# Decoder layer (Mamba, cross-attention, mixture of experts): routing in the attention loop, experts in fixed regions, output scattered per tile

## The chip, the cores and the metric

The kernel runs on one core of one Trainium2 chip. The metric is the device time of one execution in microseconds (us), the median of three runs. Engines are named as in the profile: PE (TensorE matmul), PEld (its weight load), DVE (VectorE), ACT (ScalarE), POOL (GpSimd), SP (the queue that issues most DMAs).

## The reference, cut to what matters

```python
x = layernorm(x + mamba(x))                        # x: 16 batches x 256 tokens x 128
x = layernorm(x + cross_attention(x, ctx))         # 16 heads, 1601 keys per batch
# experts: E = 8, hidden 512, one expert per token
logits = x @ router_w + router_b
top1 = argmax(softmax(logits))
for i in range(8):
    a, g = split(x @ w1[i] + b1[i])
    y = (a * sigmoid(g)) @ w2[i] + b2[i]
    out = out + where(top1 == i, y, 0)
x = layernorm(x + out)
```

## The kernel before, in words

Each of the three stages is one program block with its own instruction list per engine; a stage begins when every engine has ended the one before. All order is written out by hand, with semaphores between the engines. `X` holds all 4096 tokens in SBUF as 32 tiles of 128.

**Mamba stage.** It also loads what the experts need later (the first weights `w1`, the router's weight) and fills `x_slots`, a table in DRAM of 39 x 128 rows of 512 B, with zeros (4 DMAs, lines 257 and 258).

**Attention stage.** A hardware loop over the 16 batches. An iteration has 52 steps, 4 groups of 4 heads by 13 tiles of keys. A step has two score matmuls (L1328), their exponentials on ACT (L1416), `attend` (L1297), and some of the next groups' `unit` matmuls (L1285), whose row maxima DVE reduces (L1465) through three buffers. At chosen steps (table `ROUNDS`) stands a "bank round": a small piece of PE work into the bank `ps_x` that ACT or DVE drains. Round `x` (step 6) transposes the next batch's tokens, `ctx` (from step 8) its keys; `turn` and `logit` (steps 33 and 38) transpose the normalised tokens of the batch before and multiply them with the router's weight; DVE copies the 16 logits of each row to a table. POOL, in its own order: copy of the next batch's tokens `xs` (L1137), split of its keys (L1150, L1153), split of queries and keys, then for each group `spread_q` (L1171) and `spread_v` (L1181), the last of which waits for the last `attend` of the batch, and so runs when PE is in the next iteration. PE's round `x` waits for `xs_ready`, and its round `ctx` for `keys2_ready`.

**Experts stage.** Logits of the last two tiles; then DVE finds for all tokens the expert, the place in it and the slot (about 25 instructions), with two PE matmuls that count (L1716, L1717). POOL scatters the 32 tiles of `X` to `x_slots` by slot (L1693), while DVE splits `w1` in two parts (L1887, L1890). Then come 39 tiles of 128 slots: SP loads `xt`, PE transposes (L1729), `up` (L1738, L1741), `turn_act` (L1750), `down` (L1759, L1761), with ACT (L1793, L1797, L1801) and DVE (L1895, L1899, L1904) between them, software-pipelined over two tiles. SP stores each `yt` in `y_slots`. When all are stored, POOL gathers 32 tiles back in token order (L1698), DVE adds `X` and normalises in 8 groups of 4 tiles, and SP writes the output.

```python
            for t in range(NT):
                pool.indirect_dma_start(x_slots[:, :], bass.IndirectOffsetOnAxis(ap=slot[:, t:t + 1], axis=0),
                                        X[:, PAD + t, :], None).then_inc(S["scattered"], 16)
            for k in range(UT):
                pool.wait_ge(y_out[k], 16 * (TE // UT + 1))
            for t in range(NT):
                pool.indirect_dma_start(Y[:, t, :], None, y_slots[:, :],
                                        bass.IndirectOffsetOnAxis(ap=slot[:, t:t + 1], axis=0)).then_inc(gathered[t // GT], 16)
```

Of the kernel before, what the change touches and what calls it, by code (L numbers as in the profile page):

```python
# [4 lines left out]
F32 = mybir.dt.float32  # L5
F32R = mybir.dt.float32r
I32 = mybir.dt.int32
# [4 lines left out]
P = 128  # L12
# [7 lines left out]
TE = NT + E - 1  # L20
BC1, BC2 = E * 2 * HID // P, E * D // P
# [3 lines left out]
def build_program(nc, a, out):  # L25

    with ExitStack() as ctx:
# [11 lines left out]
        pre.logits = sb("router_logits", [P, PAD + NT, E])  # L39
        pre.x_slots = nc.dram_tensor("x_slots", (TE * P, D), F32, kind="Internal").ap()  # L40
        for name in ("weights_in", "router_in", "slots_zeroed"):
            pre.sems[name] = ctx.enter_context(nc.semaphore(name))
# [23 lines left out]
def newton(dve, out, v, r, t1, t2, step, base):  # L66
# [8 lines left out]
    dve.wait_ge(step, base + 4)  # L75

# [7 lines left out]
def mamba_stage(nc, a, X, ident, ones, pre):  # L84
# [20 lines left out]
    with ExitStack() as ctx:  # L105
# [87 lines left out]
        zero = sb("zero", [P, TE, D // 4])  # L193
# [19 lines left out]
        def _(sp):  # L213
# [42 lines left out]
            v = pre.x_slots.rearrange("(p t) (q c) -> p t q c", p=P, q=4)  # L256
            for q in range(4):
                sp.dma_start(v[:, :, q, :], zero[:, :, :]).then_inc(pre.sems["slots_zeroed"], 16)

            sp.wait_ge(pre.sems["slots_zeroed"], 64)  # L260
# [3 lines left out]
        def _(pool):  # L264
# [13 lines left out]
            pool.memset(zero[:, :, :], 0.0).then_inc(S["zero_ready"], 1)  # L278
# [619 lines left out]
def in_turn(eng, pairs, pair):  # L898
# [5 lines left out]
    for j in range(pairs - 3, pairs):  # L904
# [23 lines left out]
          18: ("k", 3), 20: ("v", 0), 21: ("v", 1), 22: ("max", 2), 24: ("v", 2), 25: ("v", 3), 28: ("norm", 1), 33: ("turn", 0),  # L928
          35: ("max", 3), 38: ("logit", 0), 43: ("norm", 2), 48: ("max", 4)}
# [8 lines left out]
def round_of(b, kind, n):  # L938
# [7 lines left out]
              "turn": 256, "logit": 128}  # L946
# [22 lines left out]
def attention_stage(nc, a, X, ident, pre):  # L969
# [3 lines left out]
    with ExitStack() as ctx:  # L973
# [3 lines left out]
        def pb(name, shape):  # L977
# [51 lines left out]
                 "xs_ready parts_ready qblk_ready v_ready keys_in o_copied o_rec ln_steps lnv_done r_ready").split()  # L1029
# [32 lines left out]
        def _(sp):  # L1062
# [29 lines left out]
            load_keys(0)  # L1092
            sp.wait_ge(S["keys2_ready"], 4)
# [28 lines left out]
        def _(pool):  # L1122
            pool.memset(own[:, :, :], 0.0).then_inc(S["own_done"], 1)
            pool.wait_ge(S["own_done"], 1)
            for part in range(3):
# [6 lines left out]
                pool.wait_ge(S["own_done"], 3 + 2 * part)  # L1132
            pool.wait_ge(S["small_done"], 1)
# [59 lines left out]
            with pool.Fori(0, NB) as b:  # L1193
# [8 lines left out]
                for g in range(G4):  # L1202
                    if g == 1:
# [3 lines left out]
                        copy_x(b - 1, b * 2 + 3)  # L1207
                    pool.wait_ge(stack_in[g], b * 64 + 128)
# [3 lines left out]
                    spread_v(g, b * (4 * KT) + KT * (g + 5))  # L1212

        @block.tensor
        def _(pe):
# [5 lines left out]
            def bank_round(kind, n, rounds, b):  # L1221
# [209 lines left out]
        def _(dve):  # L1431
# [38 lines left out]
            def drain(kind, n, rounds, b):  # L1470

                if kind not in ("max", "norm", "out", "logit"):
                    return
# [86 lines left out]
UT = 3  # L1560
# [402 lines left out]
```

## Time and profile before

| | |
|---|---|
| median of 3 runs | 2463.59 us (2451.07 to 2470.03) |
| the profiled execution: its own time, its span | 2450.74 us, 2447.9 us |
| mean granted TensorE clock | 0.895 of full speed |
| stages in the profiled span | mamba 0 to 518, attention 518 to 2143, experts 2143 to 2448 us |
| busy | PE 83%, DVE 73%, ACT 54%, POOL 35% |

A group of the profile gives a source line, the engine, the tile written and the tile read, the count, the busy time and the mean of one, then the idle time of the engine just before them with what ended it. "Releaser" is the instruction whose semaphore ended a wait.

### The profile page before, as it was taken

The numbers are of one execution on the slowest core, as the hardware profiler recorded it, in microseconds if no ns is written. First come the engines' busy times: TensorE is split into PE (matmuls) and PEld (weight loads), VectorE is DVE, ScalarE is ACT, GpSimd is POOL, SyncE is SP. The second block draws the span as 40 slices with busy tenths as digits, with TensorE's granted clock in tenths as the row PEclk, the third lists the DMA queues.
The fourth block names the chain that finished last, engine by engine and source line by source line (L and its number), as shares of the span: only waits on it lengthen the run. The fifth ranks groups of instructions, "written<-read, shape, count | busy, mean of one in ns | idle before, by whom it ended". The sixth has DMA issues, their size and how long they took to land. (4 is left out here: it accounts for less than half of the span.)

```text
span 2447.9 us, 48720 instructions
## 1 busy us (share of the span) xinstructions
PE 2026.0 (83%) x13818; PEld 1395.2 (57%) x13819; DVE 1774.8 (73%) x3589; ACT 1313.5 (54%) x2625; POOL 860.1 (35%) x1296
## 2 busy tenths in 40 slices
PE   3656666549999999999999999999999999909991
PEld 2545554446666666666666666666666666605660
DVE  6999999967776777777777667767676676742225
ACT  3444444423666666666666666666666665602231
POOL 3555555633333323223323333233232322450004
PEclk8787887867999999999999999999999999957995
DMA  6000000011211202112112112021111120220102
GB/s 151 1 1 0 0 0 1 0 40 35 49 31 25 43 20 48 41 22 49 31 32 46 34 25 43 20 49 31 32 38 36 31 43 20 48 68 26 30 28 74
DMA packets 93277, 82.22 MB, mean 34 GB/s; under 512 B 61349, under 2 KB 83502, under 8 KB 93102
## 3 DMA queue, kind: packets, MB, share of 16 engines
q1 hardware_dynamic: 91054, 75.35, 14.1%
q0 software_dynamic: 2048, 4.20, 0.6%
q8 instruction: 152, 2.49, 0.4%
q14 instruction: 23, 0.19, 0.0%
HBM read 21.37 MB, written 9.31 MB: 13 GB/s over the span
## 5 line engine op out<-in xcount | busy, mean ns | idle before, releaser
L1465 DVE TENSOR_REDUCE mx<-ps_m 128x1 f32<-128x400 f32 (+1 forms) x2093 | 1077.4, 567 | 429.1 <-PE ps_m L1285 428.0
L1416 ACT ACTIVATE pT<-ps_s 128x512 f32<-128x512 f32 (+1 forms) x1664 | 868.2, 601 | 405.5 <-PE ps_s L1328 367.5
L1285 PE MATMUL ps_m<-stack,qblk 96*128 96x400 f32 (+1 forms) x2093 | 778.1, 381 | 9.2 <-issue 4.5
L1328 PE MATMUL ps_s<-qblk,stack 97*128 97x512 f32 (+1 forms) x1664 | 711.4, 428 | 60.0 <-issue 47.4
L1285 PEld LDWEIGHTS ps_m<-stack,qblk 96*128 96x128 f32 x2093 | 406.1, 197 | 195.2 <-DVE mx L1465 141.5
L1297 PE MATMUL ps_o<-pT,V 128*32 128x256 f32 (+1 forms) x6672 | 463.0, 397 | 0.0
L1328 PEld LDWEIGHTS ps_s<-qblk,stack 97*128 97x128 f32 (+1 forms) x1664 | 320.3, 192 | 187.8 <-ACT pT L1416 64.5
L1171 POOL TENSOR_TENSOR qblk<-stack,own 96x1024 fp32r<-96x1024 f32 x68 | 128.7, 1893 | 577.2 <-DMA stack<-parts 443.2
L1297 PEld LDWEIGHTS ps_o<-pT,V 128*32 128x32 f32 (+1 forms) x6672 | 178.3, 112 | 171.4 <-ACT pT L1416 59.5
L1164 POOL TENSOR_TENSOR parts<-kq,unit_col 128x1601 fp32r<-128x1601 f32 (+1 forms) x32 | 55.4, 1731 | 460.3 <-ACT kq L1368 459.1
L1181 POOL TENSOR_TENSOR V<-vn,bv 128x32 f32<-128x32 f32 (+1 forms) x884 | 188.1, 250 | 32.3 <-PE ps_o L1297 24.7
L294 POOL TENSOR_TENSOR dB<-du,b_sb 128x1024 f32<-128x1024 f32 x56 | 173.4, 3096 | 73.4 <-ACT b_sb L492 64.5
L365 PE MATMUL ps_y<-hC,ident 128*128 128x256 f32 x512 | 165.5, 485 | 10.7 <-DVE y L694 5.6
L772 DVE TENSOR_TENSOR_SCAN h<-dA,dB 128x1024 f32<-128x1024 f32 x64 | 172.1, 2689 | 0.8 <-ACT dA L499 0.7
L365 PEld LDWEIGHTS ps_y<-hC,ident 128*128 128x128 f32 x512 | 124.1, 251 | 37.9 <-DVE y L694 7.3
L304 POOL TENSOR_TENSOR hC<-h,c_sb 128x1024 f32<-128x1024 f32 x32 | 85.2, 2664 | 145.7 <-DVE h L772 87.8
L358 PE MATMUL ps_c<-bc,pick 128*128 128x256 f32 x256 | 53.0, 337 | 93.7 <-DVE hC L781 85.7
L499 ACT ACTIVATE dA<-delta,a_neg 128x255 f32<-128x255 f32 x256 | 108.5, 498 | 23.1 <-DVE h L772 16.7
L1899 DVE TENSOR_TENSOR act_<-sg,e_ps_h 128x512 f32<-128x512 f32 x39 | 26.8, 687 | 108.9 <-ACT sg L1797 108.9
L1698 POOL DMA_INDIRECT Y<-y_slots,slot x32 | 30.5, 952 | 202.8 <-DMA y_slots<-yt 193.4
L358 PEld LDWEIGHTS ps_c<-bc,pick 128*128 128x128 f32 x256 | 41.6, 226 | 103.7 <-DVE hC L781 94.1
L492 ACT ACTIVATE b_sb<-ps_b 128x1024 f32<-128x1024 f32 x64 | 64.8, 1013 | 45.8 <-PE ps_b L358 45.8
(286 smaller groups left out, 2076.5 us busy)
## 6 DMA issues: line engine op xcount, KB each, us to landing
stack<-parts SPq DMA_DIRECT2D x136, 232.1 KB, 3.6
stack<-parts SPq DMA_DIRECT2D x68, 200.1 KB, 2.7
keys<-in_ctx_dram SPq DMA_DIRECT2D x18, 384.0 KB
w<-in_L_ffn_w_dram SPq DMA_DIRECT2D x8, 512.0 KB, 7.5
xt<-x_slots SPq DMA_DIRECT2D x42, 64.0 KB, 1.8
x_slots<-zero SPq DMA_DIRECT2D x4, 624.0 KB, 11.3
y_slots<-yt SPq DMA_DIRECT2D x39, 64.0 KB, 1.5
stack<-parts SPq DMA_DIRECT2D x68, 32.0 KB, 2.5
```

Source lines behind the costliest of these rows:

```text
L294: pool.tensor_tensor(out=dB[:, c % 2, :, :], in0=du[:, :].unsqueeze(1).to_broadcast([P, CH, L]), in1=b_sb[:, c % 2, :, :], op=ALU.mult).th ...
L358: last = pe.matmul(ps[:, n, :], pick[:, c * CH + n, :], bc[:, par, s, :], start=True, stop=True)
L365: last = pe.matmul(ps_y[:, 0:L], ident[:, :], hC[:, hc_buf(c), n, :], start=(c == 0 and n == 0), stop=(c == NCH - 1 and n == CH - 1))
L499: last = act.activation(dA[:, c % 2, n, 1:], delta[:, 1:], ACT.Exp, scale=a_neg[:, k:k + 1])
L772: dve.tensor_tensor_scan(flat(h[:, c % 2, :, :]), flat(dA[:, c % 2, :, :]), flat(dB[:, c % 2, :, :]), 0.0, ALU.mult, ALU.add).then_inc(S[" ...
L1171: pool.tensor_tensor(out=qblk[0:SR, g, :, :], in0=stack[0:SR, g, LK:].bitcast(F32).unsqueeze(1).to_broadcast([SR, HG, L]), in1=own[:, :, : ...
L1181: pool.tensor_tensor(out=V[0:p, t, heads, 0:DK], in0=vn[0:p, t, cols].rearrange("p (h d) -> p h d", d=DK), in1=b_v[0:p], op=ALU.add).then_ ...
L1285: pe.matmul(ps_m[:, m_buf(w), 0:cols], qblk[0:SR, g, head, P * tile:P * tile + P], stack[0:SR, g, k0:k0 + cols], start=True, stop=True).th ...
L1297: last = pe.matmul(ps_o[32 * h:32 * h + 32, g % 2, :], V[0:r, kt, HG * g + h, :], pT[0:r, s % (2 * PAIRED), h, :], start=(kt == 0), stop=( ...
L1328: pe.matmul(ps_s[0:r, half % 3, :, :], stack[0:SR + 1, g, P * kt:P * kt + r], qblk[0:SR + 1, g, 2 * i:2 * i + 2, :], start=True, stop=True ...
L1416: act.activation(pT[0:r, step % (2 * PAIRED), 2 * i:2 * i + 2, :], ps_s[0:r, half % 3, :, :], ACT.Exp, scale=DK ** -0.5).then_inc(S["exps" ...
L1465: dve.reduce_max(mx[:, par, u // 4, quarter:quarter + 1], ps_m[:, m_buf(w), 0:QUARTER[quarter][1]], AX.X).then_inc(S["reduced"], 1)
```

## The change

Each expert gets a fixed region of 4096 slots in `x_slots` (32,768 rows and 256 spare ones), and a second table `ids` holds for each slot the number of its token, or a number out of bounds. The mamba stage fills both: 32 DMAs of zeros, 512 KB each in rows of 4 KB, and one of ids.

In the attention loop DVE adds the router's bias in place of the copy of the logits, chooses the expert (steps 35 to 39, one instruction each), and after a new round `rank` on PE (step 44, two matmuls of 16 columns) computes the position and the slot (5 instructions there, 3 in steps 45 to 47, 3 in step 48). `turn` and `logit` move to steps 32 and 34, `max 3` to 36. At the end of its iteration POOL sends the two tiles of the batch before: two scatters of rows, two of ids, and waits until they have landed. In the first iteration they go to the spare rows.

The experts stage routes only the last batch, and computes a table of the tile's place. ACT makes the first part of `w1`, DVE the second. A tile's `x` stays in SBUF (6 buffers); DVE adds it to `y`, takes the moments, and every third tile normalises three; ACT computes their roots, with its table switched before and after; POOL scatters three tiles straight to the output by the ids, out-of-bounds rows left out. `y_slots`, the gather and the final normalisation loop are gone.

```diff
@@ attention_stage, POOL, in the loop over batches
                         copy_x(b - 1, b * 2 + 3)
+                        pool.tensor_tensor(out=pre.xsc[:, :, :], in0=xs[:, :, :], in1=unit_col[:, 0:1].unsqueeze(2).to_broadcast([P, 2, D]),
+                                           op=ALU.mult).then_inc(S["xsc_ready"], 1)
...
                     spread_v(g, b * (4 * KT) + KT * (g + 5))
+                pool.wait_ge(pre.sems["routed"], b * ROUTE + 9)
+                pool.wait_ge(S["xsc_ready"], b + 1)
+                pool.sem_inc(S["sending"], 1)
+                send_rows(pool, pre)
+                pool.wait_ge(pre.sems["scattered"], b * SENT + SENT)
+                pool.sem_inc(pre.sems["sent"], 1)
+def send_rows(pool, pre):
+    for t in range(2):
+        at = bass.IndirectOffsetOnAxis(ap=pre.slot[:, t:t + 1], axis=0)
+        pool.indirect_dma_start(pre.x_slots[:, :], at, pre.xsc[:, t, :], None).then_inc(pre.sems["scattered"], 16)
+        pool.indirect_dma_start(pre.ids[:, :], at, pre.token_i[:, t:t + 1], None).then_inc(pre.sems["scattered"], 16)
@@ attention_stage, PE
+                elif kind == "rank":
+                    pe.wait_ge(pre.sems["routed"], b * ROUTE + 5)
+                    for t, m in enumerate((pre.tri, pre.allone)):
+                        last = pe.matmul(bank[:, 2 * E * t:2 * E * t + 2 * E], m[:, :], pre.oh[:, :, :].rearrange("p t e -> p (t e)"),
+                                         start=True, stop=True)
@@ attention_stage, DVE
-                    dve.tensor_copy(pre.logits[:, bass.ds(b * 2, 2), :], ps_x[:, 0:2 * E].rearrange("p (t e) -> p t e", e=E)).then_inc(S["bank_free"], 1)
+                    dve.tensor_tensor(out=pre.lg[:, :, :], in0=ps_x[:, 0:2 * E].rearrange("p (t e) -> p t e", e=E),
+                                      in1=pre.br[:, :].unsqueeze(1).to_broadcast([P, 2, E]), op=ALU.add).then_inc(S["bank_free"], 1)
@@ experts_stage, ACT
+            for e in range(E):
+                act.activation(w1_hi[:, e, :], w1_lo[:, e, :].bitcast(F32), ACT.Copy).then_inc(S["w_hi"], 1)
+            def root(g):
+                act.preload_act_table_set("natural_log_exp_and_others")
+                act.wait_ge(S["ve_ready"], g + 1)
+                act.activation(lnv[:, :], ve[:, :], ACT.Ln).then_inc(S["lnv_done"], 1)
+                act.wait_ge(S["lnv_done"], g + 1)
+                act.activation(rr[:, 0, :], lnv[:, :], ACT.Exp, scale=-0.5).then_inc(S["r_ready"], 1)
+                    if m % UT == 2:
+                        root(i * (BODY // UT) + m // UT)
+                        act.preload_act_table(ACT.Sigmoid)
@@ experts_stage, DVE
-                dve.tensor_copy(yt[:, k, :], ps_y[:, 0:D]).then_inc(S["y_sb"], 1)
+                dve.tensor_tensor(out=z[:, k, :], in0=ps_y[:, 0:D], in1=xt[:, k, :], op=ALU.add).then_inc(S["y_sb"], 1)
+                dve.wait_ge(S["y_sb"], n + 1)
+                dve.bn_stats(stt[:, k % UT, :], z[:, k, :]).then_inc(S["moments"], 1)
@@ experts_stage, POOL: both loops over NT are gone, and
+            for g in range(TE // UT):
+                pool.wait_ge(S["z_done"], g + 2)
+                for n in range(UT * g, UT * g + UT):
+                    pool.wait_ge(id_in[n % XB], 16 * (n // XB + 1))
+                    pool.indirect_dma_start(rows_out, bass.IndirectOffsetOnAxis(ap=idt[:, n:n + 1], axis=0), zn[:, n % XB, :], None,
+                                            bounds_check=NB * L - 1, oob_is_err=False).then_inc(z_out[n % XB], 16)
```

On POOL, the end of an iteration of the loop over batches, before (`V` is the last group's values; the branch is the loop's):

```order
L1171 TENSOR_TENSOR qblk<-stack,own 96x1024 [waits a_scores]
L1211 REGISTER_ALU [waits a_qblk_ready]
L1181 TENSOR_TENSOR V<-vn,bv 128x4x8 [waits a_pv]
L1181 TENSOR_TENSOR V<-vn,bv 128x4x8 x11
L1181 TENSOR_TENSOR V<-vn,bv 65x4x8
L1183 REGISTER_ALU
L1193 REGISTER_ALU [waits a_v_ready]
L1193 COMPARE_AND_BRANCH
```

and in the changed kernel, from the same `V`:

```order
L1276 TENSOR_TENSOR V<-vn,bv 128x4x8 [waits a_pv]
L1276 TENSOR_TENSOR V<-vn,bv 128x4x8 x11
L1276 TENSOR_TENSOR V<-vn,bv 65x4x8
L1278 REGISTER_ALU
L1310 REGISTER_ALU [waits a_v_ready]
L158 DMA x_slots<-xsc,slot 33024x128 [waits routed,a_xsc_ready]
L159 DMA slot_tokens<-token_i,slot 33024x1
L158 DMA x_slots<-xsc,slot 33024x128
L159 DMA slot_tokens<-token_i,slot 33024x1
L1288 REGISTER_ALU [waits scattered]
L1288 COMPARE_AND_BRANCH
```

Four indirect DMAs and the wait for their landing now stand between the last `V` and the next iteration's first instruction, the copy `xs`.

On ACT, one tile of the experts' loop that ends a group of three, in the changed kernel; before, the next `x_hi` followed `aT` at once:

```order
L1921 ACTIVATE x_hi<-e_ps_t 128x128 [waits e_xt_ps]
L1925 ACTIVATE sg<-e_ps_h 128x512 [waits e_h_ps]
L1929 ACTIVATE aT<-e_ps_t 128x512 [waits e_at_ps]
L1933 ACT_TABLE_LOAD
L1934 ISA
L1935 ACTIVATE e_lnv<-e_ve 128x3 [waits e_ve_ready]
L1937 ACTIVATE e_rr<-e_lnv 128x3 [waits e_lnv_done]
L1953 ACT_TABLE_LOAD
```

Two table loads and two small activations stand there in every third tile.


## Rows read from the trace of the kernel before

**Rows 1.** PE, PEld, DVE, ACT, POOL busy (instructions); clock; DMA share; GB/s.

```profile
552.00:2143.00 1591.00, 1518.92 (x11646) 1017.61 (x11645) 1158.53 (x2658) 1006.96 (x2020) 511.76 (x1109) 0.95 0.17 35
2143.00:2207.00 64.00, 3.72 (x10) 2.38 (x10) 24.54 (x47) 1.67 (x2) 35.78 (x35) 0.50 0.24 68
2207.00:2229.00 22.00, 20.48 (x50) 12.07 (x50) 3.71 (x9) 4.16 (x10) 0.00 (x0) 0.52 0.05 15
2229.00:2391.00 162.00, 162.00 (x793) 109.13 (x791) 45.37 (x107) 48.77 (x107) 0.00 (x0) 1.00 0.10 29
```

**Rows 2.** Chain that ended last: start, duration, step.

```profile
2159.56 1.57 POOL x_slots L1693
...
2203.14 2.24 DMA x_slots<-X,slot
...
2393.66 1.10 PE e_ps_y L1761 x8
...
2436.47 2.55 DMA Y<-y_slots,slot
```

**Rows 3.** Timeline of POOL, experts stage: one scatter beside the split, one after it.

```profile
2165.82 1.97 POOL L1693 DMA_INDIRECT x_slots<-X,slot  x1 [0.30 <-issue]
...
2173.91 0.97 POOL L1693 DMA_INDIRECT x_slots<-X,slot  x1 [0.30 <-issue]
```

**Rows 4.** Groups by line: work of the kinds that the experts stage gets.

```profile
L492 ACT ACTIVATE b_sb<-ps_b 128x1024 f32<-128x1024 f32 x64 | 64.8, 1013 | 45.8 <-PE ps_b L358 45.8
L1890 DVE TENSOR_TENSOR w<-w,w_hi 128x1024 fp32r<-128x1024 f32 x8 | 9.2, 1212 | 0.0
L1789 ACT ACT_TABLE_LOAD x1 | 1.3, 1283 | 0.0
```

**Rows 5.** Timeline in the experts loop, one tile.

```profile
2235.74 0.59 ACT L1801 ACTIVATE aT<-e_ps_t 128x512 f32<-128x512 f32 x1
...
2239.77 0.60 ACT L1797 ACTIVATE sg<-e_ps_h 128x512 f32<-128x512 f32 x1 [2.36 <-PE e_ps_h L1741]
...
2241.24 0.14 PEld L1729 LDWEIGHTS e_ps_t<-ident,xt 128*128 128x128 f32 x1
```

**Rows 6.** Timeline of PE: the round logit.

```profile
1132.85 0.51 PE L1244 MATMUL ps_x<-wr,xf 128*128 128x8 f32 x4
```

**Rows 7.** Waits of PEld, 1073 to 1099, then 1099 to 1127: total, times, longest.

```profile
PEld ps_m L1285 <- DVE mx L1465: 3.3, 8, 0.7
PEld ps_m L1285 <- DVE mx L1465: 2.2, 6, 0.4
```

**Rows 8.** Timeline of POOL: a loop edge at 1065 us, and the last one.

```profile
1064.83 2.77 POOL L1181 TENSOR_TENSOR V<-vn,bv 128x32 f32<-128x32 f32 x13 [0.16 <-PE ps_o L1297]
1068.20 0.61 POOL L1137 TENSOR_TENSOR xs<-X,unit_col 128x256 f32<-128x256 f32 x1 [0.60 <-POOL V L1181]
...
2138.89 2.75 POOL L1181 TENSOR_TENSOR V<-vn,bv 128x32 f32<-128x32 f32 x13 [0.16 <-POOL qblk L1171]
```

**Rows 9.** Round x in two batches: PE; then POOL copy and PE.

```profile
1073.40 0.38 PE L1237 MATMUL ps_x<-ident,xs 128*128 128x128 f32 x2
...
1356.09 0.61 POOL L1137 TENSOR_TENSOR xs<-X,unit_col 128x256 f32<-128x256 f32 x1 [0.61 <-POOL V L1181]
...
1363.61 0.38 PE L1237 MATMUL ps_x<-ident,xs 128*128 128x128 f32 x2
```

**Rows 10.** Columns of rows 1: after a short and a long loop edge.

```profile
1060.00:1063.40 3.40, 3.02 (x11) 2.16 (x15) 1.66 (x3) 1.88 (x4) 0.62 (x1) 0.59 0.53 110
1346.00:1357.50 11.50, 9.83 (x45) 6.27 (x49) 4.36 (x9) 5.16 (x9) 5.90 (x16) 0.56 0.12 25
```

**Rows 11.** DMA issues: queue, count, KB each, median us from issue to landing.

```profile
x_slots<-X,slot POOLq DMA_INDIRECT x32, 2.2
b<-b_parts SPq DMA_DIRECT2D x2, 32.0 KB, 5.5
```

**Rows 12.** Timeline of SP: the zeros.

```profile
32.54 18.50 SPq L258 DMA_DIRECT2D x_slots<-zero  x4
```

More of the change, by code:

```diff
@@ L38, in build_program @@
         pre.wr = sb("wr", [P, E])
-        pre.logits = sb("router_logits", [P, PAD + NT, E])
-        pre.x_slots = nc.dram_tensor("x_slots", (TE * P, D), F32, kind="Internal").ap()
-        for name in ("weights_in", "router_in", "slots_zeroed"):
+        pre.x_slots = nc.dram_tensor("x_slots", (E * ROOM + SPARE, D), F32, kind="Internal").ap()
+        pre.ids = nc.dram_tensor("slot_tokens", (E * ROOM + SPARE, 1), I32, kind="Internal").ap()
+        pre.br = sb("br", [P, E])
+        pre.tri = sb("tri", [P, P])
+        pre.allone = sb("allone", [P, P])
+        pre.numi = sb("numi", [P, 64], I32)
+        pre.num = sb("num", [P, 64])
+        pre.lanei = sb("lanei", [P, 2], I32)
+        pre.lane = sb("lane", [P, 2])
+        pre.region = sb("region", [P, E])
+        pre.run = sb("run", [P, E])
+        pre.mid = sb("mid", [P, E])
+        pre.live = sb("live", [P, 1])
+        pre.dump = sb("dump", [P, 2])
+        pre.token = sb("token", [P, 2])
+        pre.token_i = sb("token_i", [P, 2], I32)
+        pre.slot = sb("slot", [P, 2], I32)
+        pre.slotf = sb("slotf", [P, 2])
+        pre.lg = sb("lg", [P, 2, E])
+        pre.best = sb("best", [P, 2])
+        pre.low = sb("low", [P, 2, E])
+        pre.place = sb("place", [P, 2, E])
+        pre.first = sb("first", [P, 2])
+        pre.oh = sb("oh", [P, 2, E])
+        pre.pos = sb("pos", [P, 2, E])
+        pre.sel = sb("sel", [P, 2, E])
+        pre.xsc = sb("xsc", [P, 2, D])
+        for name in ("weights_in", "router_in", "slots_zeroed", "br_in", "scattered", "sent", "routed"):
             pre.sems[name] = ctx.enter_context(nc.semaphore(name))
@@ L1470, in drain @@
             def drain(kind, n, rounds, b):
-                if kind not in ("max", "norm", "out", "logit"):
+                if kind not in ("max", "norm", "out", "logit", "rank"):
                     return
@@ L1490, in drain, with route @@
                                       op=ALU.add).then_inc(S["bank_free"], 1)
+            def route(b, k):
+                if k == 1:
+                    dve.wait_ge(S["bank_free"], round_of(b, "logit", 0))
+                elif k == 7:
+                    dve.wait_ge(S["bank_free"], round_of(b, "rank", 0))
+                else:
+                    dve.wait_ge(pre.sems["routed"], b * ROUTE + k - 1)
+                (choose_expert if k < 6 else make_slot)(dve, pre, k).then_inc(pre.sems["routed"], 1)
             def end_batch(b, n):
@@ L1701, in _ @@
+            for n in range(TE - UT, TE):
+                pool.wait_ge(z_out[n % XB], 16 * (n // XB + 1))
         @block.tensor
@@ L1853, in _ @@
-            link(dve.tensor_reduce(out=best[:, :], in_=lg[:, :, :].rearrange("p e t -> p t e"), op=ALU.max, axis=AX.X))
-            link(dve.tensor_tensor(out=hit[:, :, :], in0=lg[:, :, :], in1=over(best[:, :]), op=ALU.is_lt))
-            link(dve.scalar_tensor_tensor(out=place[:, :, :], in0=hit[:, :, :], scalar=float(E), in1=along(num[:, 0:E]),
-                                          op0=ALU.mult, op1=ALU.add))
-            link(dve.tensor_reduce(out=first[:, :], in_=place[:, :, :].rearrange("p e t -> p t e"), op=ALU.min, axis=AX.X))
@@ new lines, in _ @@
+            link(dve.tensor_tensor(out=count[:, :], in0=pre.run[:, :], in1=pre.region[:, :], op=ALU.subtract))
+            link(dve.tensor_tensor(out=full[:, :, :], in0=edge[:, :].unsqueeze(1).to_broadcast([P, E, NT]),
+                                   in1=count[:, :].unsqueeze(2).to_broadcast([P, E, NT]), op=ALU.is_lt))
+            link(dve.tensor_reduce(out=nt[:, :], in_=full[:, :, :], op=ALU.add, axis=AX.X))
+            dve.tensor_scalar(gap[:, :], nt[:, :], -1.0, float(ROOM // P), ALU.mult, ALU.add)
```

369 lines of the change are left out of this document (201 added, 168 removed).

## The prediction

> **What bounds the kernel now.** I read first the busy time by stretch. In the attention loop PE is busy 1519 of 1591 us at 0.95 of full clock; from 2143 to 2207 us it does almost nothing (3.7 of 64 us); 2207 to 2229 it runs at 0.52; after that it is never idle [rows 1]. So attention and the experts' tile loop are bound by PE, and between and behind them lie stretches bound by something else. The chain of waits names it: POOL's scatters from 2159.56 until the last lands at 2205.44; then the tiles; then, after the last `down` matmul at 2394.76, the gathers, the last landing at 2439.0, and the normalisation until the span ends at 2447.9 [rows 2]. The first stretch is 62 us ahead of the first tile, the second 53.1 us behind the last. The change attacks both, and pays inside the attention loop, where PE has no room. The sum is made against the profiled execution, 2450.7 us (span 2447.9), which lies 0.5% under the median of 2463.6.
>
> **Ahead of the tiles.** A scatter costs POOL 0.97 us and 0.30 of issue, and 1.97 beside DVE's split of `w1` [rows 3]; 32 of them are gone. What comes instead:
> - The stage opens later. POOL's last `V` ends at 2141.64 [rows 8]; before it may leave the block it now issues four indirect DMAs, 0.3 + 4 x 0.97 + 3 x 0.30, and waits 2.2 for a landing [rows 11]: 2148.9 in place of 2143.0, **5.9 us**.
> - The last batch is routed: transposes and logits (1.1 + 1.1 us), five DVE steps of 0.2, the PE count, five more, then the send, 0.3 + 4.8 + 2.2: landed some 12 us after the opening. These lie beside the split of `w1`: eight casts on ACT at 1.01 (its row of the same shape), eight subtractions on DVE at 1.15 to 1.21 [rows 4]. DVE comes to them after 8 to 10 us, so the split ends 19.4 after the opening and is last. First transpose at 2148.9 + 19.4 = 2168.3 in place of 2207.3 (the landing at 2205.44, then a tile's load; the busy time turns there [rows 1, 2]): **39 us** gained. Bounds: 30 (DVE's table and casts in series) to 46 (DVE at the split at once).
>
> **Behind the tiles.** After the last `down`: add to x 0.3, moments 0.3, variance 0.85, root 0.45, the refinement 0.8, three scalings 0.85, three scatters 3 x 1.27 less one overlapped, landing 2.5 [rows 2, 3], end 0.3: 9.3 in place of 53.1, **44 us** gained. Bounds 38 to 46.
>
> **In the tile loop.** PE sets the pace, 162 of 162 us busy [rows 1], and its work is the same, so this costs nothing if the others stay hidden. The narrowest is ACT: in every third tile it has two table loads of 1.28 [rows 4] and two small operations behind `aT`, which ends at 2236.33; 2.96 more is 2239.3. The next gate may start at 2239.77, and PE's next transpose waits until 2241.24 [rows 5]. The little `x_hi` between them fits as well, by 0.1 to 1.2 us. DVE (45 of 162 us) gets some 1 us per tile; POOL and SP are idle there. I take 0; the bound is 12 groups x 2.2 = 26, if `x_hi` and the gate are each pushed behind the loads.
>
> **The zeros.** 16.8 MB in place of 2.5. The four DMAs of before took 18.5 us [rows 12], 135 GB/s; at that pace 124 us, over by about 170 us, and the mamba stage, which needs no DMA then, lasts until 518. Cover enough: 0. It is bounded by the few us in which the first loads share the engines.
>
> **In the attention loop, PE and DVE.** The round `rank` is two matmuls in f32 like `logit`, 0.5 us [rows 6]: 16 x 0.5 = **8 us**, straight on the bound. DVE gets 11 small operations beside the one it had, about 2.2 us a batch. What DVE's extra work costs PE is seen in the loads' waits for the row maxima: 3.3 us in a stretch in which DVE has 3.2 us of other operations, 2.2 in one without [rows 7]. A third of extra DVE time comes through: 0.7 a batch, but half of these operations lie where DVE waits; I take 0.5, **8 us**. Bounds 0 and all of it, 35.
>
> **In the attention loop, POOL.** This is the term on which most hangs. The send stands between the last `V` and the copy `xs`. It shifts that copy, and everything behind it on POOL, by 0.3 + 4 x 0.97 + 3 x 0.30 less the 0.6 that POOL already spends at the edge, plus 2.2 from issue to landing [rows 3, 8, 11]: 5.1 - 0.6 + 2.2 = 6.7. How much of it is covered? In the batch of 1065 us `xs` ends at 1068.81 and PE takes it at 1073.40: 4.6 of slack. In that of 1356 us it ends at 1356.70 and PE takes it at 1363.61: 6.9 [rows 8, 9]. The difference is TensorE's clock behind the loop edge: low for 3.4 us in the first batch, for over 10 in the other [rows 10]. Six batches of the profiled execution are of the short kind and nine of the long (the same transpose stands 290.2 us apart over three batches, two of 95.5 and one of 99.1 [rows 9]). The send costs 6.7 - 4.6 = 2.1 in the short ones and nothing, by 0.2, in the long ones: 6 x 2.1 = **13 us**. The next consumer is hit no harder: the round `ctx` has nearly the same slack, and is late by the same delay, once. The landing is the doubtful piece. The ids go in rows of 4 B, and no row shows such a scatter; the nearest are the scatter of whole rows at 2.2 and a load of small pieces at 5.5 [rows 11]. I take 2.2, since it is the same kind of DMA to the same kind of place, and keep 5.5 for the range. The other bound is the whole shift bared every time, 15 x 6.7 = 100; below, 0.
>
> A word on a rule beside this: the Trainium skill, "SBUF — State Buffer", section "Who interferes with whom", has DVE operations with two SBUF inputs compete with GpSimd, and reductions not. The scatter beside the subtraction agrees: 1.97 against 0.97 [rows 3]. In the loop DVE mostly reduces from PSUM, so by that rule the sends run at 0.97. A second rule speaks against the change: "DMA: Bandwidth & Descriptors", section "Specifications", has writes under 512 B done as read-modify-write; the ids are 4 B. By it the landing lies towards 5.5 and the sum up to 47 us higher, which is the first rival below.
>
> **Sum.** 2450.7 - 39 - 44 + 8 + 8 + 13 = 2396.7. A send that stalls in short batches only makes the kinds more alike: with all batches long it would come to 2396.7 + 6 x (3.6 - 2.1) = 2406. The median lies 12.9 us over the profiled execution, as three or four more long batches would give; they cost 1.5 each now, so **2400 us**, 2.6% faster. The size of the disputed terms gives this case a range of 2385 to 2420, with a chance of **0.62**.
>
> **Rivals.**
> 1. *The ids land late, or the issue is slow.* At 5.5 the shift is 10.0: 5.4 bared in six batches, 3.1 in nine, 60 in place of 13, so 2444 at most, and 2420 to 2444 with the bounds between. For it: 4-byte rows, never seen here. Against: POOL needs only the landing, which even for the 512-byte rows is 2.2. Chance 0.17.
> 2. *The shift is hidden and DVE's operations too.* PE would find other work at the edge; 2396.7 - 13 - 8 = 2376, 2370 to 2385. For it: the rounds can drift by a step. Against: PE's order is fixed and it waits for `xs` in place. Chance 0.11.
> 3. *The table loads stall the tile loop*, + 26: 2423. For it: a margin of 0.1 us at the gate. Against: PE works two tiles ahead. Chance 0.06.
> 4. *Slower than before.* PE's pause at round `x` costs its clock: the gap of 3 us at a loop edge is followed by 3.4 to 11 us at 0.56 to 0.59 of full clock [rows 10], at a price of 1.5 to 5 us. Were the pause in each of 15 batches 3 to 5 us and each followed by such a stretch, the loop would lose 70 to 130 us, about what is left of the 83 gained after the 16 above, or more. It decides from (83 - 16) / 15 = 4.5 us a batch. Against: the pause I work out is 2.1 us and falls in a stretch of dense work. Chance 0.04.
>
> **How the numbers follow.** About 1% is what a measurement of this kernel can tell from no change: 24.6 us, so faster ends at 2439 and slower begins at 2488. The main case, the hidden one and the tile loop's are faster (0.79), and so is a third of rival 1 (0.05); its other two thirds and a piece of rival 4 are within 1% (0.12 or so), the rest of rival 4 slower: 0.84, 0.12, 0.04. The range from 2374 to 2440 leaves out the low end of rival 2, the top of rival 1 and rival 4, together under 2 in 10.
>
> **What would show it.** In the changed kernel's profile: the first transpose of a tile some 20 us behind the opening of the last stage, with DVE's subtractions of `w1` as what ends the wait; 9 to 10 us from the last `down` to the end; a pitch of 4.5 us a tile with no wait for ACT; on POOL four indirect DMAs of about 0.97 between `V` and `xs`, and at PE's round `x` a wait for `xs` of 2 us in short batches and none in long ones; loads of `unit` that wait for DVE up to a microsecond longer in the steps of the routing. The prediction is wrong if an indirect DMA takes POOL 2 us or more in the loop (the shift then grows by 4 and 5 us a batch come bare), if the landing comes at 5, if TensorE's clock drops at round `x` as it does at the loop's edge, or if ACT's two loads in every third tile lengthen the pitch.

## The result and the profile after

The changed kernel takes 2540.8 us (median of 4 runs, 2537.4 to 2542.7) where the kernel before takes 2459.3 (2451.1 to 2470.0): ratio 1.0327, with an interval of 1.0282 to 1.0373. It is **3.3% slower**; 2.6% faster was forecast. The profiled execution took 2540.4 us (span 2537.5), and the span of the one before 2447.9: 89.6 us more. By stretches, from the starts of the same instructions in both traces:

| stretch | before | after | difference | forecast |
|---|---|---|---|---|
| up to the first round `x` in the loop | 588.35 | 589.30 | +1.0 | 0 |
| 15 batches, first to last round `x` | 1464.9 | 1612.6 | +147.7 | +29 |
| last round `x` to the opening of the last stage | 89.7 | 112.0 | +22.3 | +5.9 |
| opening to the first tile's transpose | 64.3 | 19.0 | -45.3 | -45 |
| the tiles, to the end of the last `down` | 187.4 | 191.4 | +4.0 | 0 |
| from there to the end | 53.1 | 13.3 | -39.8 | -44 |

What the change was to save, it saved. The loss lies in the loop and at its end.

Busy time in the 15 batches before, the same after, and a short stretch behind one round `x` of the changed kernel (columns as in [rows 1]):

```profile
588.35:2053.30 1464.95, 1401.36 (x10847) 941.42 (x10846) 1061.20 (x2432) 943.19 (x1891) 464.77 (x990) 0.96 0.17 35
589.30:2201.90 1612.60, 1448.78 (x10907) 968.19 (x10905) 1089.89 (x2672) 949.63 (x1892) 528.95 (x1061) 0.93 0.16 33
1128.70:1133.30 4.60, 4.59 (x24) 2.76 (x25) 1.33 (x5) 0.90 (x3) 3.96 (x4) 0.55 0.00 0
```

Before, these batches ran at 0.96 of full clock and PE was busy 1401 of 1465 us; they run at 0.93 now and PE is busy 1449 of 1613 us. What PE waited for (total, times, longest; the first two lines have no counterpart before):

```profile
PE ps_x L1340 <- POOL xs L1232: 85.4, 15, 9.7
PE ps_s L1436 <- DMA qblk<-negT: 15.6, 16, 1.0
PE e_ps_t L1831 <- PEq L1060: 23.7, 1, 23.7
PE e_ps_t L1854 <- DVE w L2003: 14.4, 1, 14.4
```

85.4 us at round `x`, 15 times. And POOL, which makes `xs`:

```profile
POOL xs L1232 <- DMA slot_tokens<-token_i,slot: 104.7, 15, 11.4
POOL xsc L1809 <- POOLq L1060: 13.1, 1, 13.1
```

POOL stood still 104.7 us for the landing of the token numbers, 7.0 in the mean and 11.4 at most, and 13.1 more between the last send and the next stage, of which only part is the landing (below). One loop edge on POOL, to be laid beside [rows 8]:

```profile
1111.81 2.76 POOL L1276 TENSOR_TENSOR V<-vn,bv 128x32 f32<-128x32 f32 x13 [0.16 <-POOL qblk L1266]
1115.52 1.03 POOL L158 DMA_INDIRECT x_slots<-xsc,slot  x1 [0.95 <-POOL V L1276]
1116.86 0.97 POOL L159 DMA_INDIRECT slot_tokens<-token_i,slot  x1 [0.30 <-issue]
1118.13 0.97 POOL L158 DMA_INDIRECT x_slots<-xsc,slot  x1 [0.30 <-issue]
1119.40 0.97 POOL L159 DMA_INDIRECT slot_tokens<-token_i,slot  x1 [0.31 <-issue]
1128.05 0.61 POOL L1232 TENSOR_TENSOR xs<-X,unit_col 128x256 f32<-128x256 f32 x1 [7.68 <-DMA slot_tokens<-token_i,slot]
```

`V` ends at 1114.57 and `xs` starts at 1128.05: 13.5 us, 0.6 before. The four issues take 0.97 to 1.03 each; behind them lie 7.7 us in which nothing runs on POOL. The issues of the whole run, each kind in a line (count: shortest/median/longest in ns, first and last start), and what DVE did beside the four issues above:

```profile
L158 POOL DMA_INDIRECT x_slots<-xsc,slot x34: 954/974/1190, 682.4 to 2323.2; - x34
L159 POOL DMA_INDIRECT slot_tokens<-token_i,slot x34: 958/966/1150, 683.9 to 2324.5; - x34
1116.68 2.50 DVE L1573 TENSOR_REDUCE mx<-ps_m 128x1 f32<-128x400 f32 x5 [1.32 <-PE ps_m L1393]
```

Both kinds cost 0.97 us in the median, 1.19 at most and never 1.97 [rows 3], with DVE's reductions beside them. That agrees with the rule of the Trainium skill ("SBUF — State Buffer", "Who interferes with whom") that DVE's reductions do not compete with GpSimd. PE at the same edge, to be laid beside [rows 9]:

```profile
1121.71 0.35 PE L1393 MATMUL ps_m<-stack,qblk 96*128 96x400 f32 x1
1128.71 0.69 PE L1340 MATMUL ps_x<-ident,xs 128*128 128x128 f32 x2 [6.65 <-POOL xs L1232]
1129.33 1.94 PE L1405 MATMUL ps_o<-pT,V 128*32 128x256 f32 x16
```

It stands 6.65 us at round `x`. The row of 1128.70 above shows the rest of the price: after the pause it runs at 0.55 of full clock for 4.6 us, and the 16 matmuls of an `attend` take 1.94 us, not 1.07.

The opening of the last stage, POOL, POOL, DVE and PE:

```profile
2299.78 0.96 POOL L159 DMA_INDIRECT slot_tokens<-token_i,slot  x1 [0.30 <-issue]
...
2313.88 0.39 POOL L1809 COPY xsc<-X 128x256 f32<-128x256 f32 x1 [13.14 <-POOLq L1060]
...
2323.56 9.16 DVE L2003 TENSOR_TENSOR w<-w,w_hi 128x1024 fp32r<-128x1024 f32 x8
...
2332.83 0.45 PE L1854 MATMUL e_ps_t<-ident,xt 128*128 128x128 f32 x1 [14.45 <-DVE w L2003]
```

The last issue ends at 2300.74, the stage opens at 2313.86. These 13.1 us are two things: 7.6 us until the send has landed and POOL goes on, and then 5.3 us in which POOL executes a DRAIN, the instruction with which its part of the stage ends. Here it is in the changed kernel, in the kernel before, and at the very end of the changed kernel (shortest/median/longest in ns, start):

```profile
L1060 POOLq DRAIN  x1: 5296/5296/5296, 2308.3 to 2308.3; - x1
L973 POOLq DRAIN  x1: 39/39/39, 2141.8 to 2141.8; - x1
L1709 POOLq DRAIN  x1: 3567/3567/3567, 2533.7 to 2533.7; - x1
```

From the opening, the first transpose comes after 19.0 us, when DVE's split is done, as forecast (19.4). And the end of the tile loop, ACT, PE, DVE and POOL:

```profile
2518.91 1.28 ACT L1933 ACT_TABLE_LOAD   x1
...
2520.66 1.28 ACT L1953 ACT_TABLE_LOAD   x1
...
2521.95 0.60 ACT L1929 ACTIVATE aT<-e_ps_t 128x512 f32<-128x512 f32 x1
...
2522.80 0.32 PE L1884 MATMUL e_ps_y<-b,two 2*128 x1 [1.28 <-ACT aT L1929]
...
2523.04 1.16 PE L1886 MATMUL e_ps_y<-w,aT 128*128 x8
...
2524.24 0.29 DVE L2017 TENSOR_TENSOR z_rows<-e_ps_y,xt 128x128 f32<-128x128 f32 x1 [1.39 <-PE e_ps_y L1886]
...
2531.30 0.98 POOL L1818 DMA_INDIRECT out_dram<-out_rows,idt  x1 [0.30 <-issue]
```

The pitch of a tile is 4.51 us, before 4.52: the table loads do not lengthen the loop. Only at the last tile does `aT` stand behind both of them, so that PE waits 1.28 us for it. The whole stretch of the tiles, before and after:

```profile
2207.33:2394.75 187.42, 185.40 (x859) 123.47 (x859) 49.46 (x117) 54.80 (x119) 0.00 (x0) 0.94 0.10 28
2332.83:2524.20 191.37, 188.69 (x859) 125.54 (x859) 87.59 (x334) 90.62 (x167) 33.43 (x34) 0.92 0.09 24
```

Of the 4.0 us more, 0.7 is idle time of PE and 3.3 is the same work at a lower granted clock. That is not the change: with the same experts stage e3 below takes 187.5, and e11, with the experts stage of before, 194.2.

### The profile page after: what moved, and what is told of

The parts are those of the page before. It is cut to its first block and busy times, and to the rows that moved or that the text cites. A ratio compares the mean times of both kernels' runs of the same rounds, so it can differ in the third digit from the quotient of the medians.

```text
span 2537.5 us, 49704 instructions
## 1 busy us (share of the span) xinstructions
PE 2089.0 (82%) x13882; PEld 1432.5 (56%) x13883; DVE 1805.0 (71%) x3915; ACT 1361.1 (54%) x2667; POOL 910.1 (36%) x1358
## 3 DMA queue, kind: packets, MB, share of 16 engines
q1 hardware_dynamic: 71262, 84.93, 13.9%
## 5 line engine op out<-in xcount | busy, mean ns | idle before, releaser
L1393 PE MATMUL ps_m<-stack,qblk 96*128 96x400 f32 (+1 forms) x2093 | 789.0, 386 | 9.1 <-issue 4.5
L1436 PE MATMUL ps_s<-qblk,stack 97*128 97x512 f32 (+1 forms) x1664 | 719.6, 432 | 75.9 <-issue 47.6
L1393 PEld LDWEIGHTS ps_m<-stack,qblk 96*128 96x128 f32 x2093 | 413.1, 200 | 206.7 <-DVE mx L1573 134.8
L1405 PE MATMUL ps_o<-pT,V 128*32 128x256 f32 (+1 forms) x6672 | 478.5, 407 | 0.0
L1436 PEld LDWEIGHTS ps_s<-qblk,stack 97*128 97x128 f32 (+1 forms) x1664 | 326.2, 196 | 209.3 <-ACT pT L1524 84.2
L451 PE MATMUL ps_y<-hC,ident 128*128 128x256 f32 x512 | 168.5, 491 | 10.5 <-DVE y L780 5.5
L1818 POOL DMA_INDIRECT out_dram<-out_rows,idt x39 | 38.3, 983 | 168.3 <-DVE out_rows L2034 160.4
L1340 PE MATMUL ps_x<-ident,xs 128*128 128x128 f32 x34 | 11.3, 432 | 86.0 <-POOL xs L1232 85.4
```

What stands on the lines that cost most here:

```text
L451: last = pe.matmul(ps_y[:, 0:L], ident[:, :], hC[:, hc_buf(c), n, :], start=(c == 0 and n == 0), stop=(c == NCH - 1 and n == CH - 1))
L1393: pe.matmul(ps_m[:, m_buf(w), 0:cols], qblk[0:SR, g, head, P * tile:P * tile + P], stack[0:SR, g, k0:k0 + cols], start=True, stop=True).th ...
L1405: last = pe.matmul(ps_o[32 * h:32 * h + 32, g % 2, :], V[0:r, kt, HG * g + h, :], pT[0:r, s % (2 * PAIRED), h, :], start=(kt == 0), stop=( ...
L1436: pe.matmul(ps_s[0:r, half % 3, :, :], stack[0:SR + 1, g, P * kt:P * kt + r], qblk[0:SR + 1, g, 2 * i:2 * i + 2, :], start=True, stop=True ...
```

## The experiments

e2, e3 and e4 leave out work that the result needs (the token numbers, or the sends of all batches but the last); they tell times only. In the table, the pitch is the mean over the 15 distances between rounds `x`; idle and low clock are sums over the loop by stretches of 1 us (low clock: the us that PE was busy, weighted so that 0.5 of full clock counts whole); the ratio is to the kernel before, with its interval.

| kernel | pitch | PE waits for `xs` | PE idle | low clock | median | ratio |
|---|---|---|---|---|---|---|
| before | 97.7 | 0 | 64 | 108 | 2459 | |
| changed | 107.5 | 85.4 | 164 | 186 | 2541 | 1.033 (1.028 to 1.037) |
| e4, no send | 99.0 | 0 | 80 | 89 | 2391 | 0.973 (0.967 to 0.979) |
| e2, two sends, rows only | 100.1 | 0 | 85 | 111 | 2415 | 0.983 (0.977 to 0.989) |
| e1, landing waited for later | 100.4 | 1.6 | 88 | 115 | 2433 | 0.990 (0.985 to 0.995) |
| e3, four sends of 512 B | 102.5 | 12.2 | 108 | 139 | 2456 | 1.000 (0.997 to 1.002) |
| e10, numbers in rows of 64 B | 102.1 | 10.5 | 106 | 131 | 2454 | 1.000 (0.998 to 1.002) |
| e9, numbers 512 B apart | 102.7 | 9.7 | 109 | 142 | 2457 | 1.001 (0.998 to 1.004) |
| e5, send moved | 100.4 | 0 | 87 | 120 | 2436 | 0.990 (0.983 to 0.997) |
| e6, moved and packed | 99.5 | 0 | 79 | 107 | 2401 | 0.974 (0.970 to 0.978) |
| e7, e6 with the last roots together | 99.4 | 0 | 79 | 105 | 2401 | 0.975 (0.971 to 0.978) |
| e8, before, with 4 multiplications | 101.8 | 24.3 | 98 | 168 | 2522 | 1.025 (1.021 to 1.029) |
| e11, before, with 6 | 105.8 | 77.6 | 140 | 213 | 2593 | 1.056 (1.047 to 1.064) |

The columns close: pitch x 15, less the idle time, less half the low clock, is 1347 us for the kernel before, 1346 for e8 and 1340 for e11, and 1356 to 1362 for all that route in the loop. So the routing adds about 13 us of PE work, and the rest of every difference is idle time and clock.

### Is it the landing?

My first theory was that the landing behind the send holds `xs`, and with it PE; the rival was that issue or routing make up most of it. e1 leaves the send where it is and waits for it in the middle of the next iteration:

```diff
                 send_rows(pool, pre)
-                pool.wait_ge(pre.sems["scattered"], b * SENT + SENT)
-                pool.sem_inc(pre.sems["sent"], 1)
...
+                        pool.wait_ge(pre.sems["scattered"], b * SENT + SENT)
+                        pool.sem_inc(pre.sems["sent"], 1)
                         pool.tensor_tensor(out=pre.xsc[:, :, :], in0=xs[:, :, :], ...
```

> The changed kernel with the sends at the same place, but POOL waits for their landing only in the middle of the next iteration, before it overwrites the rows sent (one send to the spare rows is added ahead of the loop); the wait at the end of the stage stays. Theory 1 (the landing, 7.0 us in the mean over 15 loop edges, is what makes PE wait at round x and lowers its clock): the copy xs moves only by the issue, some 5.4 us, against a slack of 4.6 to 6.9; PE's wait for xs falls from 85 us to under 15, the pitch of a batch from 107.5 to about 99, the time to about 2415 us. Rival (the issue of four DMAs, or the routing on DVE and PE, makes up most of it): the pitch stays above 103 and the time above 2480.

PE's wait for `xs` in it:

```profile
PE ps_x L1346 <- POOL xs L1236: 1.6, 3, 0.6
```

From 85.4 us to 1.6, and 107 us off the loop. Waiting for the landing is the cause of that part, the largest. The time is 18 us above the expectation: the pitch is 100.4, not 99. The routing explains little of it, since the kernel without sends (e4, next) has 99.0: over that one e1 has 8 us more of idle time and 13 (half of 115 less 89) more of clock, which come with the four issues or with what they send.

e4 takes the send out of the loop altogether, and so prices the routing:

```diff
                 pool.sem_inc(S["sending"], 1)
-                send_rows(pool, pre)
-                pool.wait_ge(pre.sems["scattered"], b * SENT + SENT)
                 pool.sem_inc(pre.sems["sent"], 1)
```

In e2, e3 and e4 the mamba stage also fills the spare rows of the tables, which the sends no longer do.

> The changed kernel with no send in the attention loop at all (only the last batch is sent; the rest is left out), the routing on PE and DVE kept. It prices the routing: with the term I took, 0.5 us for the round rank and 0.5 for DVE, the pitch is 98.7 (before 97.7) and the time about 2385. If DVE's 11 small operations come through whole, the pitch is 100.4 and the time about 2410.

Measured: 99.0, or 20.4 us over the loop (16 were in the sum), and 2391. The 20.4 are not made up as the sum had it. The idle time of PE is 16 us more, and almost all of it is a wait for the row of maxima, once a batch, which the kernel before does not have; the wait of `unit` for DVE, which the sum priced, is 4.2 us in both. About 13 us are work of PE (above), and 10 less go to the clock.

```profile
PE ps_s L1436 <- DMA qblk<-negT: 14.6, 15, 1.0
PE ps_m L1393 <- DVE mx L1573: 4.2, 15, 0.3
```

Whether the moved round `max 3` brings this wait was not tried.

### What makes it land late?

e2 and e3 replace what is sent, with the wait in place:

```diff
# e2
-        pool.indirect_dma_start(pre.ids[:, :], at, pre.token_i[:, t:t + 1], None)...
# e3
-        pool.indirect_dma_start(pre.ids[:, :], at, pre.token_i[:, t:t + 1], None)...
+        pool.indirect_dma_start(pre.x_more[:, :], at, pre.xsc[:, t, :], None)...
```

> The changed kernel without the scatters of token numbers (two DMAs a send, not four; the numbers are left out of the computation, the last rows stay unwritten), the wait for the landing kept. Theory 1 with 4-byte rows as the slow ones: the rows of 512 B land 2.2 us after their issue, the copy xs moves by 4.8 us, the pitch is 98.5 to 99.5, the opening of the last stage takes about 8 us less, the time is about 2400. Rival (a landing behind a send takes 7 us whatever is sent): the shift is 10, the pitch about 103, the time about 2470.

> The changed kernel with the two scatters of token numbers replaced by two more scatters of 512-byte rows to a table of their own (the numbers are left out): four DMAs a send, none with 4-byte rows. If the 4-byte rows are slow: the landing takes 2.2 to 3 us, the copy xs moves by 7.5 to 8, the pitch is 99.5 to 102, the time about 2440. Rival (four indirect DMAs in a row land late because they queue): the landing stays at about 7 us and the pitch at 107, the time about 2530.

POOL's wait for the landing, in e2:

```profile
POOL xs L1233 <- DMA x_slots<-xsc,slot: 25.3, 12, 2.2
```

and in e3:

```profile
POOL xs L1235 <- DMA x_more<-xsc,slot: 25.0, 12, 2.1
```

2.1 us each time, with two DMAs and with four. So it is not the number of DMAs, it is the rows of 4 B. The other expectations were too low: the pitches of 100.1 and 102.5 lie half a microsecond above their ranges, the times 15 and 16 us above.

e3 shows more: with the landing at 2.1, as forecast, the kernel is still no faster than before. In its loop PE waits (to be laid beside the two lines of e4 above):

```profile
PE ps_m L1396 <- DVE mx L1576: 22.0, 25, 1.4
PE ps_x L1343 <- POOL xs L1235: 12.2, 11, 2.5
```

The wait for `xs` is what the forecast had for such a shift (13). But the loop is 53 us longer than that of e4: the `unit` matmuls (L1396) now wait 22.0 us for DVE in place of 4.2, and 25 us (half of 139 less 89) go to the clock. And POOL's DRAIN at the end of the stage is as long as in the changed kernel:

```profile
L1063 POOLq DRAIN  x1: 5296/5296/5296, 2228.7 to 2228.7; - x1
```

So the DRAIN does not hang on the rows of 4 B. It is 5.3 us in e9 and e10 below too, 2.7 in e2 with two DMAs a send, and 0.04 in e4, which issues none in that stage.

Two things can be meant by "rows of 4 B": that a write is short, or that the words of one expert's tokens, which get consecutive slots, lie side by side. e9 keeps single words but puts them 512 B apart; e10 writes 64 B for each, packed:

```diff
# e9
+        far = bass.IndirectOffsetOnAxis(ap=pre.far[:, t:t + 1], axis=0)      # slot * 128
+        pool.indirect_dma_start(pre.ids.rearrange("r (c o) -> (r c) o", o=1), far, pre.token_i...
# e10
+        pool.indirect_dma_start(pre.ids[:, :], at, pre.token_i[:, t, :], None)...   # 16 words a row
```

> The changed kernel with the token numbers still written as single words of 4 bytes, but 512 bytes apart (a table with 128 words a row, of which the send writes the first; DVE computes the index in one small operation more). The question: why a send with 4-byte rows lands 7 us after its last issue, and one with 512-byte rows 2.1. Theory S (a write of 4 bytes is slow by itself): the landing stays at 6 to 7 us, the time near 2540. Theory N (neighbours in one line of memory wait for each other, since the tokens of one expert get consecutive slots): the landing falls to 2 to 3 us, the pitch to 102.5, the time to about 2455.

> The changed kernel with the token's number written 16 times in a row of 64 bytes, the rows packed. Theory N (words of one line wait for each other): no two rows share 64 bytes, the landing is 2 to 3 us, the time about 2455. Theory S, if what counts is that a write is under 512 bytes: the landing stays near 7 us and the time near 2540.

POOL's wait in e9:

```profile
POOL xs L1240 <- DMA slot_tokens<-token_i,far: 27.7, 14, 2.0
```

and in e10:

```profile
POOL xs L1236 <- DMA slot_tokens<-token_i,slot: 23.4, 12, 2.0
```

2.0 us in both, the same as for 512 B. **A 4-byte write is not slow by itself; 4-byte writes packed side by side were.** The rule I had set against the change, of the Trainium skill ("DMA: Bandwidth & Descriptors", "Specifications"), that writes under 512 B are done as read-modify-write, does not explain it by the size: 4 B and 64 B landed as fast as 512 B once no two shared 64 bytes. That neighbours wait for each other there is the likeliest reading. A rival is left: in both runs every write also starts on a multiple of 64 B, and in the changed kernel most do not. Against a fixed cost for each such write speaks that the landings of the changed kernel range from 4.2 to 11.4 us with the same number of writes, but this does not settle it, and how the memory does it and where between 4 and 64 B it ends the runs do not show.

The times hold a second answer: 2457 and 2454, as for e3. With the landing cured in place, the change comes out even with the kernel before, and not at 2400.

### What does a pause cost?

The kernel before, with nothing but idle work on POOL behind the last `V`, four times in e8 and six in e11:

```diff
                     spread_v(g, b * (4 * KT) + KT * (g + 5))
+                for k in range(4):
+                    last = pool.tensor_tensor(out=idle[:, :], in0=idle[:, :], in1=idle[:, :], op=ALU.mult)
+                    last.then_inc(S["idled"], 1)
+                    pool.wait_ge(S["idled"], b * 4 + k + 2)
```

> The kernel before, with nothing but four multiplications of 128x1024 (about 12.5 us, the shift of xs in the changed kernel) on POOL behind the last V of each batch: the price of the pause by itself, without DMAs and routing. If the pause and the clock behind it explain the loop, PE waits 5 to 7 us a batch for xs, runs at about half the clock for some microseconds behind it, the pitch rises from 97.7 to 104.5 to 107 and the time to 2550 to 2590. If the clock plays no part, the pitch rises by no more than PE's wait.

A multiplication took 1.89 us, not 3.1, so `xs` moved by 8.0 us, not 12.5, and wait, pitch and time stayed under the expectation. PE's wait in e8:

```profile
PE ps_x L1245 <- POOL xs L1141: 24.3, 15, 5.0
```

1.6 us a batch, but the pitch rose by 4.1. Here is one such pause on PE, and the clock behind it:

```profile
1091.62 0.35 PE L1293 MATMUL ps_m<-stack,qblk 96*128 96x400 f32 x1
1095.24 0.44 PE L1245 MATMUL ps_x<-ident,xs 128*128 128x128 f32 x2 [3.27 <-POOL xs L1141]
1095.61 1.57 PE L1305 MATMUL ps_o<-pT,V 128*32 128x256 f32 x16
```

```profile
1096.00:1100.00 4.00, 4.00 (x25) 2.74 (x14) 2.12 (x5) 1.36 (x4) 3.29 (x4) 0.57 0.00 0
1100.00:1104.00 4.00, 4.00 (x33) 2.71 (x31) 3.23 (x14) 2.87 (x6) 0.00 (x0) 1.00 0.01 4
```

The clock falls to 0.57 behind a pause of 3.27 us and is whole again 5 us later. Of the 62 us that e8 adds to the loop, 34 are idle time and 30 (half of 168 less 108) are clock. This was rival 4 of the forecast, which I had held unlikely because the pause falls in dense work; here that did not protect the clock.

> The kernel before with six multiplications on POOL behind the last V in place of four: each took 1.89 us, so xs moves by 12.2 us, as in the changed kernel. If the loop of the changed kernel is explained by the shift of xs and the routing alone, PE waits 5 to 6 us a batch for xs and the pitch is 107.5 less the 1.4 of the routing, 106.1, the time about 2580. If it stays under 104, something else of the sends costs PE time.

```profile
PE ps_x L1245 <- POOL xs L1141: 77.6, 15, 5.6
```

`xs` moved by 12.0, PE waited 5.2 us a batch, and the pitch is 105.8; with the 1.4 of the routing 107.1, where the changed kernel has 107.5. The shift of `xs` and the routing explain its loop to 0.4 us a batch.

### Better versions

e5 moves the four DMAs and their wait behind the split of the keys, where POOL waits some 25 us a batch anyhow:

```diff
                 split_keys(b + 1)
+                pool.wait_ge(S["slot_ok"], b + 1)
+                pool.sem_inc(S["sending"], 1)
+                send_rows(pool, pre)
+                pool.wait_ge(pre.sems["scattered"], b * SENT + SENT)
+                pool.sem_inc(pre.sems["sent"], 1)
```

> The changed kernel with only the place of the send changed: it stands behind the split of the next batch's keys, where POOL then waits for PE and ACT anyhow (403 us over 16 batches before it can split keys and queries), with all four DMAs and the wait for their landing kept; the last send and its wait stay at the end of the stage. Theory 1 (what costs is that xs stands behind the send): PE's wait for xs is gone, the pitch is that of the kernel without sends, 99.0, and the time 2400 to 2410, the rest over the 2391 of that kernel being the 13 us of landing at the end of the stage. Rival (the sends cost PE something wherever they stand, by memory traffic or by DVE's waits for their end): pitch above 100.5, time above 2425.

PE never waits for `xs` in it, but 3 of the 15 pitches are 105 to 107 and the time is 2436, not 2400 to 2410. One of the three: the last numbers are issued, then SP issues the row of maxima (`negT`, 4 KB), and PE waits for that:

```profile
793.50 0.97 POOL L159 DMA_INDIRECT slot_tokens<-token_i,slot  x1 [0.30 <-issue]
...
795.82 0.68 SPq L1177 DMA_DIRECT2D qblk<-negT  x1
...
805.26 0.79 PE L1445 MATMUL ps_s<-qblk,stack 97*128 97x512 f32 x1 [4.65 <-DMA qblk<-negT]
```

The row, issued 1.4 us behind the end of the send, lets PE go only at 805.26, after 4.65 us of waiting, where this wait is 1.0 us in every other batch. So the rival may hold there: hidden from POOL, the packed words still stood beside a DMA of another queue that was late. In the changed kernel the send of this batch is the one that lands last (11.4 us), and in e6, next, which sends no short rows, the wait is 1.0 us in every batch. It is one case: that the words held the row, and whether by the DMA engines or by memory, is not shown, and the other two long batches, in which PE waits 1 to 2 us for row maxima and DVE for something that the profile does not name, stay open.

e6 also puts the number into the row, so that no short row is left:

```diff
-        pre.x_slots = nc.dram_tensor("x_slots", (E * ROOM + SPARE, D), ...
+        pre.x_slots = nc.dram_tensor("x_slots", (E * ROOM + SPARE, 132), ...   # word 128: token - 4096
-        pool.indirect_dma_start(pre.ids[:, :], at, ...
+                dve.tensor_scalar(idt[:, bass.ds(n, 1)], xt[:, k, D:D + 1], float(NB * L), None, ALU.add)
```

> As the one with the send moved, and the token's number goes as a word of the row (rows of 528 bytes, of which DVE turns one word into the index per tile), so a send is two DMAs and none has 4-byte rows; the last landing is waited for in the experts' stage, beside the logits. By the landing theory the last stage opens about 15 us earlier than with 4-byte rows: 2385 to 2395. If the opening was not held by the 4-byte rows, it stays within 5 us of the one before it.

PE's waits at the opening:

```profile
PE e_ps_t L1831 <- PEq L1055: 11.3, 1, 11.3
PE e_ps_t L1854 <- DVE w L2004: 14.4, 1, 14.4
```

11.3 in place of 23.7 (4.9 of it are still POOL's DRAIN); no pitch above 101, and 2401 us: 2.6% under the kernel before and 5.5% under the changed one. The expectation was 6 us low.

e7 puts the roots of the last two groups behind the last tile:

```diff
             act_copy(TE - 1, (TE - 1) % UT)
+            root(TE // UT - 2)
...
-            finish(groups - 1, UT)
-            for n in (TE - 2, TE - 1):
-                add_x(n, n % XB)
+            add_x(TE - 2, (TE - 2) % XB)
+            finish(groups - 1, UT)
+            add_x(TE - 1, (TE - 1) % XB)
```

> As the packed one, with ACT's roots of the last two groups of three put behind the last tile, so that no pair of table loads stands between the last gates and the last aT. In the changed kernel PE's last down waited 1.3 us for ACT and the end came 13.3 us behind it, where I had 9.3. Expected: 3 to 5 us less than the packed one; if DVE's chain sets the end, nothing.

Nothing: 2401.2 against 2400.8. From the last `down` to the end it is 13.9 us where e6 has 13.5: POOL now issues the six scatters of two groups there, one behind the other. The second branch of the expectation held in its result; what sets the end is POOL's row of issues, and not DVE's chain.

## Why the prediction was wrong

- **The landing** is the step that failed: "I take 2.2, since it is the same kind of DMA to the same kind of place". It was 7.0 in the mean. The kind was right and the place was not: consecutive words. With rows of 512 B, words 512 B apart or rows of 64 B the same kernel takes 2454 to 2457 us, so this step is some 85 of the 141 us by which the forecast fell short. The bound I kept, 5.5 from a load of small pieces, was no bound; no row of before had words written side by side, and I took its nearest row for an end of the range. The issue at 0.97 and 0.30 was right. That the rest of this sum fits is partly luck: the 2.2 of [rows 11] are counted from the start of the issue, so the last 0.97 stands in it twice, against which 0.95 in place of 0.30 pass ahead of the first issue and 0.8 from the landing to `xs`.
- **What the shift costs** would have failed too, with the landing as forecast. In e3, e9 and e10 `xs` moved by 7.1 to 7.3 us (6.7 in the sum) and PE waited 9.7 to 12.2 us for it (13 in the sum), but the loop is 46 to 56 us longer than that of e4. "The next consumer is hit no harder" did not hold: the waits of `unit` for DVE rose to about 22 us, and 21 to 27 went to the clock.
- **The slack** (4.6 and 6.9) was right: e1, with a shift of 5.2, leaves PE 1.6 us of waiting in the whole loop.
- **The clock behind the pause** was missed as well. The sum had the pause alone (13 us), and put its effect on the clock into a rival at 0.04 that was to begin at 4.5 us a batch. The measured loop has about 100 us more of idle time and 39 (half of 186 less 108) of clock. Rival 4 is what happened, at 5.7 us of waiting a batch, with rival 1's cause and a greater size; a landing at 5 and a drop of the clock at round `x` were both named as signs of being wrong. The two were weighed apart, though the one brings the other.
- **The routing**: 16 in the sum, 20.4 by e4. The size is near, the parts are not: the 8 for DVE's share in the waits of `unit` did not show, and 14.6 of waiting for the row of maxima was not in the sum.
- **Ahead of the tiles**: the opening was forecast 5.9 later and came 22.3 later after the last round `x`, by the landing (7.6), by POOL's DRAIN behind it (5.3), which no term of the sum had, and by the last `V`, which ends 4.7 us later behind round `x`; the 19.4 from the opening to the first tile were 19.0.
- **Behind the tiles**: 9.3 forecast, 13.3 measured. The end of the last three scatters takes 5.2 us from the end of the last issue to the end of the span, where I had 2.8: 3.6 of it are again a DRAIN on POOL. The rest are small steps on DVE and ACT. The tile loop is 4.0 us longer; the table loads leave its pitch alone and cost 1.3 at the last tile, and the most of it is the lower clock of this execution.
- **The zeros** cost 1.0 at most.

## What to carry to other kernels

A new wait on an engine that feeds the bound engine is paid three times: what exceeds the slack, the clock behind each pause, and whatever it holds at the next barrier. Put the wait where that engine idles, and then look at what else shares the DMA engines. Where it shifts the engine's work, look at every consumer of that engine, and not only at the first. When records are scattered by rank, do not scatter a separate table of packed single words beside them; put the word into its record, as e6 does. And count what POOL still does behind the last indirect DMA of a stage: here 5.3 us of DRAIN stood between its landing and the next stage.

## What was not expected of the hardware

- Indirect writes of single words into consecutive slots: POOL could go on 4.2 to 11.4 us after the last issue (mean 7.0); the same words 512 B apart 2.0, 64-byte rows packed 2.0, 512-byte rows 2.1.
- At the end of a stage in which POOL issued indirect DMAs stood a DRAIN on POOL of 5.3 us (changed kernel, e3, e9, e10), 5.6 (e1, e5), 4.9 (e6, e7) or 2.7 (e2), where it is 0.04 without such DMAs (before, e4). Where POOL waits for the last send there (all but e6 and e7), it came behind the landing, and was as long where the last send had taken 7.6 us to land (changed kernel) as where it had taken 1.5 (e3).
- Right behind such writes a 4 KB DMA of another queue released its consumer 9.4 us after its issue, once in the 15 batches of e5.
- A pause of 3.3 us on PE in the midst of dense work was followed by some 4 us at 0.57 of full clock; in the loop as a whole 34 us of additional idle time came with 30 us lost to the clock.
